# Moving the value-state products, filling the down projection's rows, and ranking over paired columns

### Which function is being tuned?

```python
# layer 0, sparse branch: N = 1024, k = int(1024 * 0.1) = 102
z = x_flat @ ternary_quant(W_syn).T + b_syn
topv, _ = jax.lax.top_k(z, k)
thresh = topv[:, -1:]
hidden = jnp.where(z >= thresh, jax.nn.relu(z), 0.0)
out = hidden @ ternary_quant(W_out).T + b_out
...
# layer 1, attention, second half
W2 = jnp.einsum('bhtm,bhjm->bhtj', qv * enz, es)
W2 = jnp.where(mask, W2, 0.0)
o = jnp.einsum('bhtj,bhjd->bhtd', W2, v)
...
# layer 1, feed-forward: INTER = 688
h = jax.nn.silu(gate) * up
return _ghost_linear(h, down_idx, lut)
```

### Which lines change?

Three things change. First, the products of `pT` with the value state `s_v` are issued right after the intra-tile weights (`esT x pT`), into columns 256 to 511 of banks 6 and 7, and `wm x v` is then added to them; the waits of these products move with them, to the earlier place. Second, the down projection's last chunk uses all 128 rows, of which 80 are set to zero once. Third, the search pairs column c with column c + 512: the greater of each pair go to one list of 512 and the lesser to another. The lists are searched by turns, 13 rounds of MAX8 on the greater (25 passes) and 7 on the lesser (13 passes), and the 102nd largest is the maximum, over the splits, of the minimum of an entry of each.

```diff
-N_TOP = 2 * ROUNDS
+PAIR_ROUNDS = (TOPK // 2 + 7) // 8
+TOP_ORDER = []
+for _m in range(2 * ROUNDS - 1):
+    TOP_ORDER += [(_list, _m) for _list, _rounds in enumerate((ROUNDS, PAIR_ROUNDS)) if _m < 2 * _rounds - 1]
+TOP_SKIP = (TOPK - 1 - TOPK // 2) // 8 - 1
+TOP_PASSES = len(TOP_ORDER)
+N_TOP = TOP_PASSES + 3
...
-TOP_OF = {2: (0, 7), 3: (7, 15), 0: (15, 23), 1: (23, N_TOP - 1)}
-TOP_FIRST = 8
+TOP_OF = {2: (0, 10), 3: (10, 24), 0: (24, TOP_PASSES), 1: (TOP_PASSES, TOP_PASSES)}
+TOP_FIRST = 12
...
@@ TensorE @@
                     for c in range(KI):
-                        r = P if c < KI - 1 else LAST
-                        ins = mm(bank[:, 2, 0:D], f_th[0:r, c, :], w_down[0:r, c, :], False, False)
+                        ins = mm(bank[:, 2, 0:D], f_th[:, c, :], w_down[:, c, :], False, False)
...
                     for h in range(GH):
                         lo, q = (h % 2) * M, h // 2
-                        ins = mm(bank[:, 6 - h % 2, q * P:(q + 1) * P], esT[...], pT[...], True, True)
+                        mm(bank[:, 6 - h % 2, q * P:(q + 1) * P], esT[...], pT[...], True, True)
+
+                    unit(pe, v_s2, i, g - 1 - GROUPS)
+                    if g == 1:
+                        reached(pe, reset_v, i, 1, 1)
+                    if now:
+                        unit(pe, v_sg, i, g)
+                    for h in range(GH):
+                        lo, q = (h % 2) * M, h // 2
+                        ins = mm(bank[:, 6 + h % 2, 256 + q * P:256 + (q + 1) * P], pT[lo:lo + M, q * P:(q + 1) * P], s_v[lo:lo + M, 2 * p1 + q, :], q == 0, False)
                     ins.then_inc(p_w2, 1)
...
                     unit(pe, v_w2, i, g - 1)
-                    unit(pe, v_s2, i, g - 1 - GROUPS)
-                    if g == 1:
-                        reached(pe, reset_v, i, 1, 1)
-                    if now:
-                        unit(pe, v_sg, i, g)
                     for h in range(GH):
                         q, w = h // 2, slot(h) * P
-                        mm(bank[:, 6 + h % 2, q * P:(q + 1) * P], wm[:, w:w + P], v_sb[:, p1 % 2, h * P:(h + 1) * P], q == 0, False)
-                    for h in range(GH):
-                        lo, q = (h % 2) * M, h // 2
-                        ins = mm(bank[:, 6 + h % 2, q * P:(q + 1) * P], pT[lo:lo + M, q * P:(q + 1) * P], s_v[lo:lo + M, 2 * p1 + q, :], False, q == 1)
+                        ins = mm(bank[:, 6 + h % 2, 256 + q * P:256 + (q + 1) * P], wm[:, w:w + P], v_sb[:, p1 % 2, h * P:(h + 1) * P], False, q == 1)
                     ins.then_inc(p_o, 1)
...
@@ VectorE @@
+            def l0_pairs(j):
+
+                reached(dve, z_hT, j, 1, 0)
+                reached(dve, z_sb, j, 2, 2)
+                for n, op in enumerate((ALU.max, ALU.min)):
+                    apart(dve)
+                    tt(zw[:, n * 512:(n + 1) * 512], z[:, 0:512], z[:, 512:1024], op).then_inc(z_pair, 1)
...
                 for n in steps:
-                    r, strike = n // 2, n % 2
...
+                    which, m = TOP_ORDER[n]
+                    half = zw[:, which * 512:(which + 1) * 512]
+                    r = max(0, m // 2 - TOP_SKIP) if which == 0 else m // 2
+                    top = tops[which][:, 8 * r:8 * r + 8]
...
+                        reached(dve, z_top, j, N_TOP, TOP_ORDER.index((which, m - 1)) + 1)
+                    apart(dve)
+                    if m % 2:
+                        dve.match_replace(out=half, in_to_replace=top, in_values=half, imm_value=LOW).then_inc(z_top, 1)
                     else:
-                        apart(dve)
-                        dve.max(out=top8[:, r % 2, :], in_=src).then_inc(z_top, 1)
+                        dve.max(out=top, in_=half).then_inc(z_top, 1)
...
-                ts(thr[:], top8[:, (ROUNDS - 1) % 2, k:k + 1], 0.0, None, ALU.max).then_inc(z_top, 1)
+                tt(greater[:, k - 1 - n:k - 1], greater[:, k - 1 - n:k - 1], lesser[:, n - 1::-1], ALU.min).then_inc(z_top, 1)
+                reached(dve, z_top, j, N_TOP, TOP_PASSES + 1)
+                dve.tensor_reduce(thr[:], greater[:, k - 1 - n:k], AX.X, ALU.max).then_inc(z_top, 1)
+                reached(dve, z_top, j, N_TOP, TOP_PASSES + 2)
+                ts(thr[:], thr[:], 0.0, None, ALU.max).then_inc(z_top, 1)
...
-            for n in range(N_TOP - 1):
+            for n in range(2 * ROUNDS - 1):
                 one_hot(LUT + n)
-                l0_top(0, [n])
+                l0_top(0, range(n * TOP_PASSES // (2 * ROUNDS - 1), (n + 1) * TOP_PASSES // (2 * ROUNDS - 1)))
...
                 if g >= 0:
-                    some(2)
+                    some(4)
...
-                some(2)
+                some(4)
```

More of the change, by code:

```diff
@@ L154, in build @@
         x_part = sb("x_part", [P, 2, D], F16)
-        top8 = sb("top8", [P, 2, 8])
+        tops = [sb("top_greater", [P, 8 * (ROUNDS - TOP_SKIP)]), sb("top_lesser", [P, 8 * PAIR_ROUNDS])]
         thr = sb("thr", [P, 1])
@@ L314, in build @@
         z_top = sem("z_top")
+        z_pair = sem("z_pair")
         z_hid = sem("z_hid")
@@ L377, in build @@
         v_f = sem("v_f")
+        v_fpad = sem("v_fpad")
         st_out = sem("st_out")
@@ L721, in step @@
                         lo, q = (h % 2) * M, h // 2
-                        ins = mm(bank[:, 6 - h % 2, q * P:(q + 1) * P], esT[lo:lo + M, p1 % 2, q * P:(q + 1) * P], pT[lo:lo + M, q * P:(q + 1) * P], True, True)
+                        mm(bank[:, 6 - h % 2, q * P:(q + 1) * P], esT[lo:lo + M, p1 % 2, q * P:(q + 1) * P], pT[lo:lo + M, q * P:(q + 1) * P], True, True)
+                    unit(pe, v_s2, i, g - 1 - GROUPS)
[6 more added lines that the diff above has]
+                        ins = mm(bank[:, 6 + h % 2, 256 + q * P:256 + (q + 1) * P], pT[lo:lo + M, q * P:(q + 1) * P], s_v[lo:lo + M, 2 * p1 + q, :], q == 0, False)
                     ins.then_inc(p_w2, 1)
@@ L1055, in step @@
                 if g == 0 and now:
+                    if isinstance(i, int) and i == 0:
+                        act.wait_ge(v_fpad, 1)
                     reached(act, p_gate, i, 1, 1)
@@ L1085, in step @@
                     unit(act, c_o, i, g - 2, 5, 5)
-                    copy(o_sb, bank[:, 6:8, 0:256]).then_inc(c_o, 1)
+                    copy(o_sb, bank[:, 6:8, 256:512]).then_inc(c_o, 1)
                 if nxt:
@@ L1124, in l0_top @@
                 for n in steps:
-                    r, strike = n // 2, n % 2
-                    if n == 0:
-                        reached(dve, z_sb, j, 2, 2)
-                    else:
[L1129 to L1133, removed]
-                        apart(dve)
-                        dve.match_replace(out=zw, in_to_replace=top8[:, r % 2, :], in_values=src, imm_value=LOW).then_inc(z_top, 1)
-                    else:
-                        apart(dve)
-                        dve.max(out=top8[:, r % 2, :], in_=src).then_inc(z_top, 1)
+                    which, m = TOP_ORDER[n]
@@ new lines, in l0_top @@
+                    half = zw[:, which * 512:(which + 1) * 512]
+                    r = max(0, m // 2 - TOP_SKIP) if which == 0 else m // 2
+                    top = tops[which][:, 8 * r:8 * r + 8]
+                    if m == 0:
+                        reached(dve, z_pair, j, 2, which + 1)
+                        reached(dve, z_top, j, N_TOP, 0)
+                    else:
+                        reached(dve, z_top, j, N_TOP, TOP_ORDER.index((which, m - 1)) + 1)
+                    apart(dve)
@@ L1140, in l0_hidden @@
+                    if m % 2:
+                        dve.match_replace(out=half, in_to_replace=top, in_values=half, imm_value=LOW).then_inc(z_top, 1)
+                    else:
+                        dve.max(out=top, in_=half).then_inc(z_top, 1)
             def l0_hidden(j):
-                reached(dve, z_top, j, N_TOP, N_TOP - 1)
-                k = TOPK - 8 * (ROUNDS - 1) - 1
-                ts(thr[:], top8[:, (ROUNDS - 1) % 2, k:k + 1], 0.0, None, ALU.max).then_inc(z_top, 1)
+                greater, lesser = tops
@@ new lines, in l0_hidden @@
+                n, k = TOPK // 2, TOPK - 8 * TOP_SKIP
+                reached(dve, z_top, j, N_TOP, TOP_PASSES)
+                tt(greater[:, k - 1 - n:k - 1], greater[:, k - 1 - n:k - 1], lesser[:, n - 1::-1], ALU.min).then_inc(z_top, 1)
[3 more added lines that the diff above has]
+                ts(thr[:], thr[:], 0.0, None, ALU.max).then_inc(z_top, 1)
@@ L1312, in _ @@
                         l0_zsb(0)
+                        l0_pairs(0)
                     if s == 1:
@@ L1384, in _ @@
                     ts(clip_hi, clip_hi, CLAMP, None, ALU.mult).then_inc(v_scale, 1)
-            one_hot(*range(LUT + N_TOP - 1, LUT + TOP0_AT))
+            one_hot(*range(LUT + 2 * ROUNDS - 1, LUT + TOP0_AT))
             w_low(0)
@@ L1396, in _ @@
                 if part == 0:
+                    l0_pairs(1)
                     w_low(2)
-                l0_top(1, range(2 * part, 2 * part + 2))
```

(13 more changed lines are left out.)

### What did one profiled run look like?

One profiled execution on the slowest core, in us unless ns is written; L12 is line 12 of the kernel. 1 busy time (PEld: TensorE's weight loads), 2 busy tenths in 40 slices (PEclk: granted clock), 3 DMA queues, 4 the chain that ended last, 5 costly groups with the idle time before them and its releaser, 6 DMA issues.

```text
span 1445.7 us, 30399 instructions
## 1 busy us (share of the span) xinstructions
PE 1353.2 (94%) x10380; PEld 983.9 (68%) x10380; DVE 1260.8 (87%) x1906; ACT 650.4 (45%) x1916; POOL 730.0 (50%) x840
## 2 busy tenths in 40 slices
PE   5777479999999999999999999999999999999996
PEld 3333157777777777777777777777777777777775
DVE  7899698989898999999998999899999989897542
ACT  4365634444444444444444444444444444444452
POOL 3003825464645546464556454554656455646454
PEclk9999799999999999999999999999999999999998
DMA  9150000000000000000000000000000000000000
GB/s 313 75 192 16 7 1 9 1 12 1 8 2 4 7 4 7 4 7 0 11 0 11 0 7 4 4 7 4 7 4 7 0 11 0 7 1 5 2 5 4
DMA packets 20915, 27.87 MB, mean 19 GB/s; under 512 B 2854, under 2 KB 18906, under 8 KB 19852
## 3 DMA queue, kind: packets, MB, share of 16 engines
q1 hardware_dynamic: 20876, 27.36, 5.6%
HBM read 23.16 MB, written 4.19 MB: 19 GB/s over the span
## 4 chain that ended last, share of the span: by engine, by line
PE 70%; DVE 16%; issue 7%; POOL 4%; ACT 2%; DMA 0%; DVEq 0%; POOLq 0%; SPq 0%; ACTq 0%
PE bank L510 60%; PE bank L664 3%; DVE zbuf L1135 2%; DVE zbuf L1146 2%; DVE top L1138 2%; PE bank L769 2%; DVE arena L1429 1%; PE bank L533 1%; PE bank L683 1%; DVE norm L1167 1%; PE bank L688 1%; POOL arena L1712 1%; DVE arena L1253 1%; DVE arena L1283 1%; PE bank L555 1%
## 5 line engine op out<-in xcount | busy, mean ns | idle before, releaser
L863 ACT ACTIVATE arena<-bank 128x512 f32<-128x512 f32 (+3 forms) x400 | 230.4, 610 | 394.2 <-PE bank L769 302.1
L510 PE MATMUL bank<-arena 128*128 128x128 f32 (+3 forms) x3072 | 395.5, 284 | 2.3 <-ACT arena L863 1.1
L510 PE MATMUL bank<-w_f,x_f 128*128 128x512 f16 x1536 | 360.5, 383 | 1.9 <-DVE arena L1512 1.0
L510 PEld LDWEIGHTS bank<-arena 128*128 128x128 f32 (+2 forms) x3072 | 327.4, 181 | 44.4 <-issue 21.0
L1138 DVE MAX8 top<-zbuf 128x8 f32<-128x1024 f32 x208 | 254.0, 1221 | 10.0 <-DVE zbuf L1135 2.8
L510 PEld LDWEIGHTS bank<-w_f,x_f 128*128 128x128 f16 x1536 | 143.8, 99 | 168.3 <-issue 15.9
L1135 DVE MATCH_REPLACE8 zbuf<-top,zbuf 128x1024 f32<-128x1024 f32 x192 | 232.1, 1209 | 0.2
L1700 POOL TENSOR_TENSOR arena<-arena 128x512 f32<-128x512 f32 x64 | 81.5, 1274 | 246.5 <-DVE arena L1429 245.9
L1682 POOL TENSOR_SCALAR small<-small 128x4 f32<-128x4 f32 x64 | 12.3, 193 | 258.6 <-ACT arena L1053 258.6
L1468 DVE RECIPROCAL arena<-csum 128x256 f32<-128x256 f32 x64 | 111.3, 1739 | 0.0
L1079 ACT ACTIVATE arena<-arena,small 128x64 f32<-128x64 f32 x256 | 85.5, 337 | 39.7 <-DVE small L1514 39.7
(11 more groups left out here) (237 smaller groups left out, 2420.9 us busy)
## 6 DMA issues: line engine op xcount, KB each, us to landing
wo<-in_u SPq DMA_DIRECT2D x4, 512.0 KB, 5.7
x_in<-in_u SPq DMA_DIRECT2D x16, 128.0 KB, 2.1
w_f<-in_wqT SPq DMA_DIRECT2D x2, 1024.0 KB, 5.9
w_f<-in_wvT SPq DMA_DIRECT2D x2, 1024.0 KB, 9.9
xy_scratch<-wo SPq DMA_DIRECT2D x4, 512.0 KB, 10.8
wo<-in_woT SPq DMA_DIRECT2D x1, 2048.0 KB, 8.2
xy_in<-xy_scratch SPq DMA_DIRECT2D x16, 128.0 KB, 2.0
result<-x_in SPq DMA_DIRECT2D x16, 128.0 KB, 1.7
```

The lines of the kernel that those rows point to most:

```text
L510: return pe.matmul(o, lhsT, rhs, start=start, stop=stop)
L863: return act.activation(o, i_, ACT.Copy, scale=scale)
```

### How fast was the old version?

| | |
|---|---|
| time, median of 3 | 1450.97 us (1448.97 to 1451.78) |
| profiled execution: its time, its span | 1447.48 us, 1445.7 us |
| PE busy | 1353.2 us (94%) |
| PEld busy | 983.9 us (68%) |
| DVE busy | 1260.8 us (87%) |
| ACT busy | 650.4 us (45%) |
| POOL busy | 730.0 us (50%) |
| chain that ended last | PE 70%, DVE 16%, issue 7%, POOL 4%, ACT 2% |

### What happened to the run time?

The kernel now needs 0.93% more time.

The changed kernel takes 1463.36 us (median of 4, 1462.67 to 1465.24) against 1450.09 us for the kernel before: ratio 1.0093, 95% interval 1.008 to 1.0105. It is slower by 13.3 us. The profiled execution after took 1463.69 us and has a span of 1461.8 us.

What follows compares the result with a forecast made beforehand. The prediction took TensorE to bound the steady part (396.73 of 400 us busy) and VectorE the start. From 1451 us it took 8 (move), 1.6 (full rows) and 3 (search): 1438; it predicted 1439 us, range 1431 to 1447.

Steps and rivals of the forecast that it cites:

- 8 us from the move: Value-state products joining the intra-tile weights' 64-row run: 0.1 to 0.15 us saved a unit, 64 units, 6 to 10 us.
- 1.6 us from the full rows: Down projection's last step on 128 rows, not 48: 49 ns for each of 2 instructions in 16 tiles.
- The setup gains about 3 us: Cheaper rank search at the start: on the chain of waits for the first tile, partly for the second; 3 us.
- The other fourteen tiles gain nothing by it, nor do they lose, as VectorE stays below TensorE: Rank search in the fourteen tiles after the first two: 0 us either way, with VectorE busy 372.34 of 400 us.
- The search was to cost VectorE 2 to 4 us a tile less: Rank search on VectorE: 30.4 us a tile becomes 25 to 27 with pairing, at 0.62 to 0.68 us per half width.
- less some waits: Rank search on VectorE: waits of a list on itself at its end, taken off its saving; no size of their own.
- The move was to keep what it saves: Moved value-state products: their 8 us comes off the total in full, their new waits looking met 1 to 2 us earlier.
- The way to the other side: Moved products' waits, met late behind rank passes, stop TensorE 0.3 us a unit, 19 us: 1457 us; slower given 0.06.

### Why was the prediction wrong?

The prediction was 1439 us with a range of 1431 to 1447, and faster at 0.86. Measured were 1463.36 us.

**The main cause.** TensorE waits 2.73 us in a tile of 79.59 us where it waited 0.17 us in 77.96. The largest of these waits, 1.05 us in step 0 of each tile, is for VectorE's update of the value state, which stands behind a burst of four rank passes. With only two passes ahead of that update and nothing else altered, the changed kernel took 1451.36 us: 12.0 of the 13.3 us lost are back. With the old rank search alone put back it took 1450.7 us, the time of before; with the value-state products alone put back to their old place it took 1452.94 us. So it takes both parts to lose 13 us. At this update they add up: four half-width passes end 0.68 us later than the two full ones did, and TensorE comes 0.33 us sooner.

**TensorE's work gets shorter: right for the move, too small for the rows.** Expected were 8 us from the move and 1.6 us from the full rows, 0.6 us a tile. Measured is 0.93 us a tile. Twelve instructions of the down projection took 2.88 us from their start to the next group and take 2.59, and the eight behind them took 1.00 us and take 0.89: 0.4 us a tile, where the difference of the means, 49 ns for each of two instructions, had given 0.1. That leaves about 0.53 us a tile for the move, 0.13 us a unit, as expected. The intra-tile weights and the value-state products, eight instructions each, took 0.69 + 0.64 us in two places and take 0.55 + 0.55 us in one run; the masked weights' products take 0.07 us longer, and the first scores behind the run 0.06. The Trainium skill's page "TensorEngine Tiling (Array Packing)", section "Key Properties", says that a change of tiling mode drains TensorE; the trace agrees, with the 0.23 us that one run in place of two saves.

**The setup gains about 3 us: right in size.** From the hidden values' transposes of the first tile to those of the second it is 81.96 us and was 85.81, 3.9 us less. That part of the gain stands between the first two tiles; whether the first tile's own search gained is not shown. Its transposes started at 134.26 us and before at 133.67, but with the old search put back, and so with a setup nearly that of before, they started at 137.28.

**"The other fourteen tiles gain nothing by it, nor do they lose, as VectorE stays below TensorE": this step failed.** It read a share of busy time (372 of 400 us) as slack. But the two engines hand each other work at fixed points, and some of these had no slack: in step 0 the update of the value state ended at 747.25 us and TensorE's next transposes started at 747.39, 0.14 us later; where TensorE does wait for this update, in the changed kernel, the hand-over takes 0.13 us as well. VectorE even does less than before (347 us in 400), and still comes 0.68 us later at that point. The rows that would have told it were in the trace of before: what VectorE does ahead of the update, and when TensorE comes for it.

**The search was to cost VectorE 2 to 4 us a tile less: mis-sized, and the total met by luck.** By the groups' means, 38 passes of 0.68 us, 18 loads of values, two pairings of 1.22 us and three closing operations are about 30.3 us, where 25 passes, 12 loads and one closing operation were 31.5: 1.2 us less. A pass of half the width costs 56% of a full one, and there are half as many again. The pairing took 1.22 us each on average in the steady part, not 0.62 to 0.68, and the loads of values, 1.4 us after and 1.0 before, and the closing operations, 0.5 and 0.1, were not in the sum. VectorE's whole work did come down by 3.5 us a tile (from 372.34 of 400 us at 77.96 us a tile to 347.05 at 79.59), but 1.6 us of that is three operations that were not edited and take less in the new order: from 1.72, 1.14 and 0.89 us to 1.32, 0.42 and 0.41. The waits of a list on itself were named in the prediction as "less some waits", without asking where they fall. They fall in step 0, on the burst that holds TensorE: with the passes that have no partner done first, the wait there was 0.32 us and not 1.05. That kernel still took 1467.83 us (before, on the same chip, 1452.04), as the waiting then held other releases.

**The move was to keep what it saves: wrong.** The moved products had been the work that covered ScalarE's 1.02 us copy. Without them TensorE waits 0.17 to 0.25 us in each unit, 0.76 us a tile, and reaches the value-state update 0.33 us sooner, which lengthens the wait there. With move and rows alone the kernel took 1450.7 us against 1450.67 before: the gain was given back in full. With other products put into the gap these waits were gone, but the kernel took 1461.05 us, only 2.3 us less than the changed one, as later waits grew.

**The way to the other side was named, but at the wrong place.** The prediction feared the waits that moved with the products (the gate's factor, the reset of the state). No wait is seen ahead of these products after. A wait in each unit did come, 0.17 to 0.25 us and not the 0.3 us feared, but for ScalarE's copy. The bursts of rank passes did stop TensorE, but at points that the change had not touched.

### What carries over to other kernels?

Where one engine is at 99% and another at 93%, ask of every hand-over between them how much slack it has, and not of the stretch; work taken from the one then shows as a wait on the other, as the kernel with the copy's gap filled showed (0.76 us of waits gone, 0.96 us of new ones, and a tile only 0.17 us shorter). Before moving work out of a place, ask whose latency it covers there. Half the width means more passes (38 where there were 25), and each that follows its own list directly started 0.82 to 0.92 us after the one ahead, and not 0.61 to 0.66: a list of short passes needs a partner to alternate with for its whole length, or its lone part belongs where nobody waits.

### What did the runs show of the hardware?

**Two inputs beside GpSimd.** The two pairing operations of 128x512 took 1.28 us together at 230.18 us, where GpSimd's large products started only 1.08 us later, and 2.36 us beside them. One of those products, 1.27 us on average in the kernel before, took 1.71 us here:

```profile
787.25 2.36 DVE L1138 TENSOR_TENSOR zbuf<-zbuf 128x512 f32<-128x512 f32 x2
787.61 1.45 POOL L1725 TENSOR_TENSOR arena<-arena 128x512 f32<-128x512 f32 x1
...
789.02 1.71 POOL L1726 TENSOR_TENSOR arena<-arena 128x512 f32<-128x512 f32 x1
```

The Trainium skill's page "SBUF — State Buffer", section "SBUF: two separate sides", says that a VectorE operation with two SBUF inputs and a GpSimd operation that reads SBUF exclude each other from a shared pair of ports for a whole instruction. By that, these two would stretch each other, and the trace agrees with the 2.36 and 1.71 us.

**The clock after a stall.** In the kernel with the search's pairing moved to the end of its step (1525.06 us), TensorE waited 2.12 us for VectorE; it had 0.88 us of work between 664 and 667 us, and then the granted clock fell from full speed (2.4 GHz) to half (1.2 GHz):

```profile
664.00:667.00 3.00, 0.88 (x14) 0.69 (x10) 3.00 (x8) 0.06 (x1) 2.57 (x3) 1.00 0.00 0
667.00:670.00 3.00, 3.00 (x22) 3.00 (x20) 3.00 (x6) 0.00 (x0) 0.00 (x0) 0.68 0.00 0
670.00:673.00 3.00, 3.00 (x11) 1.85 (x11) 2.09 (x7) 0.45 (x1) 0.00 (x0) 0.50 0.00 0
```

The twelve projections there took 4.54 us and not 2.75. The tiles of that kernel are 83 to 85 us long, 1 to 3 us more than TensorE's work for a tile and its waits (76.9 + 4.9 us). None of the waits of up to 1.2 us in the changed kernel shows such a fall: the granted clock is 1.00 from 240 to 1400 us.
